# Edge columns ranked pair by pair in a chain, ten seeded slots, and VectorE taking the low parts

### What is the reference?

```python
h_self = input @ W_self.T + b_self
H_all = jnp.einsum('rod,nd->rno', W_rel, input) + b_rel[:, None, :]      # 16 products of 625x512 by 512x512
msg_to_heads = H_all[rel, tails]
msg_to_tails = H_all[rel + R, heads]
agg = segment_sum(msg_to_heads, heads, N) + segment_sum(msg_to_tails, tails, N)
y = relu(h_self + agg)
out = layernorm(x + y)
```

### What was edited?

The counting, the totals, the bases and their DMA are gone. The columns are ranked in pairs (stream 0 and stream 1, so the one-hots are laid out as bucket, column of the pair, and a move reads every second element). Row 0 of a pair's one-hots holds the room left in each bucket and stream. The rank matmul of a pair gives in its row 0 the negative of the room left after it; ScalarE (`take_room`) turns its sign and writes it into row 0 of the next pair. So each of the 83 pairs needs the result of the one before. TensorE does one pair after each half (6 matmuls) of a seeded group, VectorE takes one quad's ranks per group, and a quad is moved two groups later. Ten slots are seeded instead of eight (50 groups); the `group` path through `t` and GpSimd for slots 8 and 9 is gone, VectorE makes their low parts and those of their weights, and the units of the first relation are made after groups 45 to 49.

```diff
-MARK = 1024.0
-BASE_LOW = -256.0
-BASE_HIGH = 255.0
-STEP_W = 64
+PW = BUCKETS * STREAMS
+MARK = 1023.0
+ROOM = 255.0
+FIRST_PLACE = MARK - ROOM
...
-G2 = 4
-W_DVE = 2 * G2
-W_POOL = SINGLES - W_DVE
+G2 = 5
+W_SEEDED = 2 * G2
...
+SORTED_AT = QUADS
+UNIT_AT = {SEEDED - NB + u: u for u in range(NB)}
+HOT_AT = {SORTED_AT: 0, SORTED_AT + 1: 1} | {n: u + 2 for n, u in UNIT_AT.items()}
...
+            pool.memset(before_m[:, 0:1], 1.0).then_inc(const_step, 1)
+            pool.wait_ge(const_step, 5)
+            pool.memset(before_m[0:1, :], -1.0).then_inc(const_done, 1)
...
+                def take_room(t):
+                    q, a = (t - 1) // 2, (t - 1) % 2
+                    act.wait_ge(rank_mm, rnd * PAIRS + t)
+                    act.wait_ge(hot_done, rnd * QUADS + t // 2 + 1)
+                    nc.scalar.activation(hot[0:1, t // 2, t % 2 * PW:(t % 2 + 1) * PW],
+                                         bank[rank_bank(q)][0:1, a * PW:(a + 1) * PW],
+                                         ACT.Relu, scale=-1.0).then_inc(room_done, 1)
...
+                    if n - 1 in UNIT_AT:
+                        unit_out(rnd * UPR + UNIT_AT[n - 1], UNIT_AT[n - 1], 0)
+                    if 2 * n + 1 < PAIRS:
+                        take_room(2 * n + 1)
+                    if n == OVER_HOT:
+                        act.wait_ge(move_mm, rnd * QUADS + UNDER_H)
                     act.wait_ge(h_mm, rnd * GPR + n + NB + 1)
                     nc.scalar.activation(
                         Hb[:, n // NB, n % NB, 0, :], bank[n % NB][:, :], ACT.Copy).then_inc(h_hi, 1)
-                act.wait_ge(move_mm, rnd * QUADS + QUADS)
...
+                    if 2 * n + 2 < PAIRS:
+                        take_room(2 * n + 2)
+                unit_out(rnd * UPR + NB - 1, NB - 1, 0)
+                for m in range(NB):
+                    act.wait_ge(h_t, rnd * GPR + SEEDED + m + 1)
+                    nc.scalar.activation(bank[m][:, :], acc[:, m, :], ACT.Copy).then_inc(acc_in, 1)
...
-                v.tensor_tensor(hot[0:EP, quad_slot(q), :].rearrange("p (b c) -> p b c", c=QUAD),
-                                iota_quad[0:EP, :].rearrange("p (b c) -> p b c", c=QUAD),
-                                key[:, q * QUAD:(q + 1) * QUAD].unsqueeze(1).to_broadcast([EP, BUCKETS, QUAD]),
-                                ALU.is_equal).then_inc(hot_done, 1)
...
+                return v.tensor_tensor(hot[:, q, :].rearrange("p (a b c) -> p a b c", a=2, c=STREAMS),
+                                       iota_quad[0:ROWS, :].rearrange("p (a b c) -> p a b c", a=2, c=STREAMS),
+                                       key[:, q * QUAD:(q + 1) * QUAD].rearrange("p (a c) -> p a c", a=2)
+                                       .unsqueeze(2).to_broadcast([ROWS, 2, BUCKETS, STREAMS]),
+                                       ALU.is_equal).then_inc(hot_done, 1)
             def take_ranks(rnd, q):
-                dve.wait_ge(rank_mm, rnd * QUADS + q + 1)
-                v.tensor_reduce(rank[:, q * QUAD:(q + 1) * QUAD],
-                                bank[rank_bank(q)][0:EP, 0:QW].rearrange("p (b c) -> p c b", c=QUAD),
+                pairs = min(2, PAIRS - 2 * q)
+                dve.wait_ge(rank_mm, rnd * PAIRS + 2 * q + pairs)
+                dve.wait_ge(room_done, rnd * PAIRS + min(2 * q + 3, PAIRS))
+                v.tensor_reduce(rank[:, q * QUAD:q * QUAD + pairs * STREAMS].rearrange("p (a c) -> p a c", a=pairs),
+                                bank[rank_bank(q)][0:ROWS, 0:pairs * PW]
+                                .rearrange("p (a b c) -> p a c b", a=pairs, c=STREAMS),
                                 AX.X, ALU.max).then_inc(rank_done, 1)
...
+            def count_rounds(rnd):
+                last = PAIRS - 1
+                v.tensor_reduce(most[:, :], bank[rank_bank(last // 2)][0:1, last % 2 * PW:(last % 2 + 1) * PW],
+                                AX.X, ALU.max).then_inc(round_step, 1)
+                dve.wait_ge(round_step, rnd * 4 + 1)
+                v.tensor_scalar(over[:, :], most[:, :], CAP + 0.5 - ROOM, None, ALU.is_gt).then_inc(round_step, 1)
+                dve.wait_ge(round_step, rnd * 4 + 2)
+                v.tensor_tensor(rounds_f[:, :], rounds_f[:, :], over[:, :], ALU.add).then_inc(round_step, 1)
+                dve.wait_ge(round_step, rnd * 4 + 3)
+                dve.wait_ge(rounds_read, rnd * 4 + 1)
+                v.tensor_copy(rounds_i[:, :], rounds_f[:, :]).then_inc(rounds_done, 1)
+                dve.wait_ge(rank_done, rnd * QUADS + QUADS)
+                v.tensor_scalar(gone[:, 0:PAIRS * STREAMS], rank[:, 0:PAIRS * STREAMS], FIRST_PLACE + CAP - 0.5,
+                                NO_BUCKET, ALU.is_lt, ALU.mult).then_inc(round_step, 1)
+                dve.wait_ge(round_step, rnd * 4 + 4)
+                v.tensor_tensor(key[:, 0:PAIRS * STREAMS], key[:, 0:PAIRS * STREAMS], gone[:, 0:PAIRS * STREAMS],
+                                ALU.max).then_inc(key_done, 1)
+            with dve.Fori(0, reg) as rnd:
+                dve.wait_ge(out_done, rnd * (16 * OUTS) + 1)
+                gate(dve)
+                dve.wait_ge(key_done, rnd + 1)
+                one_hot(rnd, 0)
+                dve.wait_ge(hot_done, rnd * QUADS + 1)
+                v.memset(hot[0:1, 0, 0:PW], ROOM).then_inc(room_done, 1)
+                for q in range(1, HOT_LEAD):
+                    one_hot(rnd, q)
+                for n in range(SEEDED):
+                    w_turn(rnd, n // (2 * NB), n % (2 * NB))
+                    dve.wait_ge(h_hi, rnd * GPR + n + 1)
+                    v.tensor_tensor(Hb[:, n // NB, n % NB, 1, :], bank[n % NB][:, :],
+                                    Hb[:, n // NB, n % NB, 0, :], ALU.subtract).then_inc(h_t, 1)
+                    if n < QUADS:
+                        take_ranks(rnd, n)
+                        if n + HOT_LEAD < QUADS:
+                            one_hot(rnd, n + HOT_LEAD)
+                        place(rnd, n)
+                    if n == SORTED_AT:
+                        take_sorted(rnd)
+                    if n in HOT_AT:
+                        one_hots(rnd * UPR + HOT_AT[n], HOT_AT[n], HOT_AT[n] % 2)
+                    if n == SORTED_AT - 1:
+                        count_rounds(rnd)
...
-                def count(q):
-                    h, i = q // HQ, q % HQ
+                def ranks(t):
+                    q, a = t // 2, t % 2
                     pe.wait_ge(hot_done, rnd * QUADS + q + 1)
...
+                    pe.wait_ge(room_done, rnd * PAIRS + t + 1)
+                    if a == 0:
+                        pe.wait_ge(rank_done, rnd * QUADS + max(q - 1, 0))
+                    nc.tensor.matmul(bank[rank_bank(q)][:, a * PW:(a + 1) * PW], before_m[0:ROWS, :],
+                                     hot[:, q, a * PW:(a + 1) * PW], start=True, stop=True).then_inc(rank_mm, 1)
                 def move(q):
-                    h = q // HQ
                     pe.wait_ge(placed_done, rnd * QUADS + q + 1)
                     for j in columns(q):
+                        h = j % STREAMS
                         last = nc.tensor.matmul(b_sorted[:, h * BUCKETS:(h + 1) * BUCKETS],
                                                 placed[:, j % (RING * QUAD), :],
-                                                hot[0:EP, quad_slot(q), :]
-                                                .rearrange("p (b c) -> p b c", c=QUAD)[:, :, j % QUAD],
+                                                hot[:, q, j // 2 % 2 * PW:(j // 2 % 2 + 1) * PW]
+                                                .rearrange("p (b c) -> p b c", c=STREAMS)[:, :, h],
                                                 start=False, stop=False, skip_group_check=True)
                     last.then_inc(move_mm, 1)
-                def seeded_group(n):
-                    if n % NB == 0:
-                        pe.wait_ge(w_lo, rnd * (W_DVE * KD) + (n // NB + 2) * KD)
-                    pe.wait_ge(h_seed, rnd * SEEDED + n + 1)
-                    h_products(bank[n % NB], n % NB, n // NB % 2, seeded=True)
+                def seeded_group(n, part):
+                    if part == 0:
+                        if n % NB == 0:
+                            pe.wait_ge(w_lo, rnd * (W_SEEDED * KD) + (n // NB + 2) * KD)
+                        pe.wait_ge(h_seed, rnd * SEEDED + n + 1)
+                    h_products(bank[n % NB], n % NB, n // NB % 2, part, seeded=True)
                 nc.disable_value_cache = True
                 for n in range(SEEDED):
-                    seeded_group(n)
...
+                    for part in range(2):
+                        seeded_group(n, part)
+                        if 2 * n + part < PAIRS:
+                            ranks(2 * n + part)
+                    if 1 < n <= QUADS:
+                        move(n - 2)
+                    if n == QUADS:
                         move(QUADS - 1)
-                    if n < len(RANK_BESIDE):
```

(152 more changed lines are left out.)

89 lines of the change are left out of this document (16 added, 73 removed).

### What does the profiler show before the change?

The page is one execution under the profiler, slowest core; times in us unless marked ns, Lnnn a source line. Parts: engine busy times, 40 slices in busy tenths (PEclk is TensorE's granted clock), DMA queues, the critical chain, the costliest instruction groups (busy, mean ns, idle before and its releaser), DMA issues.

```text
span 476.4 us, 7614 instructions
## 1 busy us (share of the span) xinstructions
PE 462.6 (97%) x2363; PEld 229.6 (48%) x2363; DVE 291.3 (61%) x715; ACT 172.3 (36%) x334; POOL 94.9 (20%) x90
## 2 busy tenths in 40 slices
PE   7999999999999996999999999999999999999994
PEld 5433355555555542554454455454544455455542
DVE  4987699999999599944534542543444454443016
ACT  5543443443443334734214213413413322421305
POOL 2000000000000045615303502512421521530000
PEclk9999999999999997999999999999999999999998
DMA  8711203203203204141230230131141111039103
GB/s 288 262 46 69 88 25 111 89 24 110 89 23 112 88 16 138 46 121 30 50 104 14 51 116 14 36 116 28 36 116 28 33 30 28 14 126 61 28 0 110
DMA packets 34657, 34.65 MB, mean 73 GB/s; under 512 B 27709, under 2 KB 27876, under 8 KB 32454
## 3 DMA queue, kind: packets, MB, share of 16 engines
q1 hardware_dynamic: 32028, 29.61, 22.8%
q10 hardware_dynamic: 2602, 4.71, 3.0%
HBM read 26.43 MB, written 1.28 MB: 58 GB/s over the span
## 4 chain that ended last, share of the span: by engine, by line
PE 93%; issue 2%; POOL 2%; DMA 1%; DVE 0%; ACT 0%; ACTq 0%; SPq 0%; POOLq 0%; DVEq 0%
PE bank L894 42%; PE bank L1062 36%; PE bank L942 4%; PE bank L998 4%; PE bank L912 2%; PE bank L963 2%; PE bank L990 2%; DMA wf<-in_w_self_dram 1%; POOL whl L425 1%; POOL Hb L415 1%; PE bank L919 1%; PE bank L977 1%; ACTq L610 0%; DVE stats L852 0%; DVE Hb L774 0%
## 5 line engine op out<-in xcount | busy, mean ns | idle before, releaser
L894 PE MATMUL bank<-whl,XT 128*128 128x512 f16 x960 | 222.0, 382 | 1.8 <-POOL whl L425 1.8
L1062 PE MATMUL bank<-Hb 128*128 (+1 forms) x800 | 183.4, 379 | 0.0
L894 PEld LDWEIGHTS bank<-whl,XT 128*128 128x128 f16 x960 | 93.9, 99 | 114.4 <-issue 7.5
L1062 PEld LDWEIGHTS bank<-Hb 128*128 128x128 f16 x800 | 78.0, 98 | 86.2
L425 POOL TENSOR_TENSOR whl<-wf,whl 128x512 f16<-128x512 f32 x32 | 37.4, 1167 | 237.1 <-ACT whl L493 237.1
L740 DVE TENSOR_TENSOR oh<-iota,edges 128x768 f16<-128x768 f16 x40 | 40.1, 1003 | 67.9 <-PE bank L942 67.8
L745 DVE TENSOR_SCALAR oh<-iota,edges 128x210 f16<-128x210 f16 x240 | 79.0, 399 | 0.0
L415 POOL TENSOR_TENSOR Hb<-t,Hb 128x512 f32 (+1 forms) x40 | 55.3, 1384 | 93.4 <-ACT Hb L515 93.4
L515 ACT ACTIVATE Hb<-t 128x512 f32 (+1 forms) x40 | 25.2, 629 | 111.9 <-DVE t L686 111.9
L686 DVE SCALAR_TENSOR_TENSOR t<-bias,bank 128x512 f32<-128x512 f32 x40 | 27.1, 684 | 61.1 <-PE bank L894 61.0
L544 ACT ACTIVATE Hb<-bank 128x512 f16<-128x512 f32 x40 | 23.9, 597 | 79.5 <-PE bank L894 79.5
(11 more groups left out here) (79 smaller groups left out, 182.7 us busy)
## 6 DMA issues: line engine op xcount, KB each, us to landing
wf<-in_w_dram SPq DMA_DIRECT2D x17, 1024.0 KB, 4.8
bias<-in_b_dram ACTq DMA_DIRECT2D x17, 256.0 KB, 3.1
Hb<-in_xt_dram SPq DMA_DIRECT2D x4, 320.0 KB, 5.7
wf<-in_w_self_dram SPq DMA_DIRECT2D x4, 256.0 KB, 5.9
Hb<-in_x_dram SPq DMA_DIRECT2D x1, 1024.0 KB
out_dram<-Hb SPq DMA_DIRECT2D x4, 256.0 KB
Hb<-Hb SPq DMA_TRANSPOSE x40, 2.6
Hb<-in_b_self_dram SPq DMA_DIRECT2D x1, 256.0 KB, 9.4
```

The lines of the kernel that those rows point to most:

```text
L894: last = nc.tensor.matmul(dest[:, :], XT[:, k, xh, m * P:(m + 1) * P], whl[:, wslot, wh, k * D:(k + 1) * D], start=(k, xh, wh) == mm[0] an ...
L1062: last = nc.tensor.matmul(bank[nb][:, :], lhs[:, kb, nb * P:(nb + 1) * P], Hb[:, ds(slot + d, 1), kb, hl, :].rearrange("p a d -> p (a d)") ...
```

### What were the times without the change?

| | |
|---|---|
| time, median of 3 | 476.72 us |
| the profiled execution's own time, and its span | 478.24 us, 476.4 us |
| PE busy | 462.6 us (97%), 2363 matmuls |
| DVE busy | 291.3 us (61%) |
| ACT busy | 172.3 us (36%) |
| POOL busy | 94.9 us (20%) |
| PE on the products H (L894) | 222.0 us for 960 matmuls |
| PE on adjacency by H (L1062) | 183.4 us for 800 |
| PE on ranks (L990) | 13.8 us for 42 |
| DVE on low parts of H (L774), of weights (L660), on quads' one-hots (L697) | 27.5 us for 40, 24.3 us for 36, 14.1 us for 42 |
| DVE on a unit's one-hots (L740, L745) | 40.1 us for 40, 79.0 us for 240 |
| ACT on high parts (L544), seeds (L533), 128x210 copies (L523) | 23.9 us for 40, 23.8 us for 40, 13.5 us for 40 |

### What happened to the run time?

Faster: a run takes 5.4% less time than it did.

The changed kernel takes 451.34 us (451.2 to 451.46), against 477.05 us of the kernel before on the same chip: a ratio of 0.9461, 95% interval 0.9444 to 0.9477, or 25.7 us less. The profiled span went from 476.4 to 449.5 us.

What follows compares the result with a forecast made beforehand. TensorE was taken to bound the kernel, 462.6 of 476.4 us busy. Savings of 13.2 (counting, totals) + 6 (moves) + 1.5 (ranks) + 2 (transition) = 22.7 us gave 454 us, range 447 to 464.

Steps and rivals of the forecast that it cites:

- Counting and totals: Seeded groups on TensorE: counting 10.0 us and totals 3.2 us both leave the path, 13.2 us less.
- Moves: Moves of 120 columns on TensorE: stride two instead of four takes each from 0.136 to 0.10 us, 6 us less.
- Ranks: Rank matmuls on TensorE: same 19,920 columns in 83 instead of 42, at 0.13 to 0.16 us each, 1 to 2 us less.
- The stretch after the last move: Transition: 4.3 us idle and about 2.7 us low clock become about 5 us idle, 2 us less.
- VectorE beside the ranks: Groups with ranks: VectorE needs 3.2 us against TensorE's 3.4 us, so it just fits, at 93%.
- The chain of rooms: Between rank matmuls: ScalarE needs about 1.3 us, TensorE has 1.9 us of other work; fits with about 0.5 us margin.
- The strongest way to a slower kernel: TensorE idles 0.3 us at 83 handovers, 25 us, and the clock falls (2.7 us): about 482 us; chance of slower 0.04.

### Why was the prediction right, and where its terms were off?

**The outcome.** The change was forecast to bring 476.7 us to 454 us (447 to 464), and it brought 451.34 us. The cause is what was named first: TensorE bounded the kernel, and work was taken off it. Times below are by starts, from an operation's start to the next one's on TensorE. Between the first seeded group and the first adjacency product 180.6 us became 154.1 us: 13.5 us are the counting and the totals, 8.7 us the cheaper moves, 0.1 us the ranks, 5.0 us the stretch after the last move, and 0.8 us came on top. That is 26.5 us in the traces and 25.7 us in the times, where the sum of the forecast was 22.7 us. The number came near partly by luck: the moves gave 2.7 us and the last stretch 3.0 us more than forecast, the ranks 1.4 us less, and 0.8 us of waiting had been left out.

**Counting and totals, 13.2 us forecast.** The forecast took their whole busy time off the path. They occupied 10.4 + 3.1 us. With 38 of the 42 counting matmuls taken out of the kernel before it took 471.37 us instead of 477.62, 6.3 us less where 9.4 were forecast: the first ten seeded groups became 7.4 us shorter, VectorE was then busy for all of 20 to 40 us, and TensorE waited 1.30 us for the totals. The totals were not taken out alone; that their 3.1 us leave the path is read from the trace of the changed kernel, where TensorE waits for nothing between 22 and 150 us.

**Moves, 6 us forecast, 8.7 us measured.** The forecast was that matmuls which read every second element instead of every fourth are cheaper. The mechanism (the read stride) was right and the size was off. I took busy time over count, 0.136 us, and guessed 0.10 us after it. By starts a move went from 0.1075 to 0.055 us. With the stride of four alone put back into the changed kernel it took 460.67 us, 8.5 us more by its ratio to the kernel before on the same chip (0.9639 against 0.9461). The Trainium skill, "SBUF — State Buffer", section "Door 1: The DMA port swizzle", says that accesses to the same 16-byte line of SBUF go at full rate from two to a line on. By that a float16 read of every fourth element, two to a line, would cost nothing. The trace differs, 0.105 to 0.1075 us against 0.055 us for 120 columns, and the measurement decides.

**Ranks, 1 to 2 us forecast, 0.1 us measured.** 83 matmuls of 240 columns occupy 0.105 us each, 42 of 480 occupied 0.21 us. I subtracted estimates that both came from busy times.

**The stretch after the last move, 2 us forecast, 5.0 us measured.** This is the step that failed. It was to save only 2 us, because I took 3.0 us of VectorE for the one-hots of each unit of adjacency beside the last groups, so that TensorE would still idle 5 us. It lost 3.1 us, the clock did not fall, and a unit's one-hots took about 2.1 us (0.95 for the first operation and 1.19 for the six tiles of 210 columns). The 3.0 us were a mean over the whole kernel before (40.1 / 40 + 6 x 79.0 / 240), in which GpSimd works beside many of the units. At the start of slots 8 and 9 six tiles took 3.10 us while it subtracted, and they take 1.19 us with it at rest. With GpSimd's subtractions cut to 64 columns in the kernel before, they took 1.25 us, TensorE never waited in that stretch, 0.2 us were lost there instead of 8.1, and the kernel took 470.84 us. With sixteen such subtractions put back to back into the changed kernel they took 6.71 us, and the kernel 466.13 us. The change moved the low parts to VectorE, and with that took a rival off VectorE's path; I counted the work that VectorE gains and not what it loses by GpSimd's silence. Of what TensorE still waits, the largest part, 1.75 us, is for ScalarE's copy of the sums `acc` into the banks, and only 0.49 us for VectorE.

The Trainium skill, "SBUF — State Buffer", section "Who interferes with whom", says that VectorE's `tensor_scalar` in a two-port mode and a GpSimd instruction shut each other out for the whole length of an instruction. The trace agrees as far as it shows: 1.12 us for each tile, against 1.22 us for a subtraction; in which mode the tiles ran no row tells. The page also says that operations which take at most one input from SBUF, outside these modes, are not touched, and the low part that VectorE took from a bank beside the same subtractions had its 0.68 us.

**VectorE beside the ranks.** For a group with ranks VectorE was forecast to need 3.2 us and TensorE 3.4, a fit with a little room. The period turned out as 3.01 us. TensorE set it: it never waited between 22 and 150 us, and with the stride of four put back the period rose to 3.24 us. But the room was gone, for VectorE was busy 38.34 of 40 us:

```profile
60.00:100.00 40.00, 40.00 (x239) 20.80 (x238) 38.34 (x104) 27.39 (x65) 0.00 (x0) 1.00 0.32 100
```
```profile
101.60 0.68 DVE L623 SCALAR_TENSOR_TENSOR whl<-wf,whl 128x512 f16<-128x512 f32 x1
102.24 0.69 DVE L753 TENSOR_TENSOR Hb<-bank,Hb 128x512 f16<-128x512 f32 x1
```

(a window of the changed kernel, with length and busy time of TensorE, weight load, VectorE, ScalarE and GpSimd, and VectorE's timeline.) In a group with weights to split its low part starts as the operation before it ends, at 102.24 and again at 105.25 us. It catches up only in the fifth group, which has no weights to split.

**The chain of rooms.** Each pair's rank matmul needs a row that ScalarE writes from the pair before it, the room left in each bucket. The strongest way to a slower kernel was 0.3 us of idle at each of these 83 hand-overs, from a margin of 0.5 us. There was no such idle. The timeline of the changed kernel, ScalarE's rows of room and the weight loads of the ranks that need them:

```profile
37.48 0.34 ACT L499 ACTIVATE Hb<-bank 1x240 f16<-1x240 f32 x1
37.87 0.10 PEld L901 LDWEIGHTS bank<-Hb,before_m 126*128 126x128 f16 x1 [0.18 <-ACT Hb L499]
...
102.10 0.34 ACT L499 ACTIVATE Hb<-bank 1x240 f16<-1x240 f32 x1
102.81 0.10 PEld L901 LDWEIGHTS bank<-Hb,before_m 126*128 126x128 f16 x1
103.39 0.34 ACT L499 ACTIVATE Hb<-bank 1x240 f16<-1x240 f32 x1
104.21 0.10 PEld L901 LDWEIGHTS bank<-Hb,before_m 126*128 126x128 f16 x1
```

From the end of a row of room to the next rank's weight load there are mostly 0.37 us (102.44 to 102.81) and 0.48 us. But at 37.87 us it is 0.05 us, and the load had waited 0.18 us: ahead of this row ScalarE's seed had waited 0.38 us for VectorE's low part. Such a wait of the weight load comes 8 times, and each time the matmul behind it still started in step. So the chain fits, in these places with almost nothing to spare. Only the first pair made TensorE itself wait, 0.82 us, because VectorE writes that pair's one-hots and its room after the last of the sums `acc`. I had left that out.

### What carries over to other kernels?

Take the cost of a small matmul among large ones from start to start, not from busy time over count. Before an operation's duration is carried into a new schedule, look at what GpSimd did beside it in the old one: moving GpSimd's work onto a nearly full VectorE can still gain if it unblocks VectorE's own operations. And where TensorE loses work, look how close the next engine is: 9.4 us of counting off TensorE alone, in the kernel before, shortened its stretch by 7.4 us, and the time by 6.3 us.

### What did the runs show of the hardware?

A matmul that reads 120 float16 columns with a stride of four elements occupies 0.105 us, with a stride of two 0.055 us, which by columns is the rate of a read without gaps (240 columns in 0.105 us). VectorE's `tensor_scalar` on 210 float16 columns takes 0.2 us alone and 1.12 us beside back-to-back GpSimd subtractions of 1.22 us. After 13.2 us of idle TensorE ran at a granted clock of 0.50, its lower level of 1.2 GHz; in the kernel before, waits of 2.56 and 1.76 us close to each other were followed by 6 us at 0.55; the single waits of 0.4 to 1.75 us in the changed kernel left it at 1.00.
